# An LSTM cell as one scan over pairs of columns, with token groups copied into one piece and attention reordered

### What does this kernel compute?

```python
# LSTM over the whole sequence, B=16, 512 steps
def step(carry, xp):
    h, c = carry
    gates = xp + h @ W_hh.T
    i, f, g, o = jnp.split(gates, 4, axis=-1)
    c = jax.nn.sigmoid(f) * c + jax.nn.sigmoid(i) * jnp.tanh(g)
    h = jax.nn.sigmoid(o) * jnp.tanh(c)
    return ((h, c), h)
...
# window LSTMs: after two graph convolutions give h
for p in range(1, MAX_SKIP + 1):              # MAX_SKIP = 4
    nw = Tv // p
    wins = h[:, :nw * p, :].reshape(Bv * nw, p, Hd)
    last = _lstm_last(Wih[p - 1], Whh[p - 1], bih[p - 1], bhh[p - 1], wins)
    idx = jnp.arange(nw) * p + (p - 1)
    h = h.at[:, idx, :].set(last.reshape(Bv, nw, Hd))
...
# attention: 4 heads of 32, causal, rotated q and k
scores = jnp.einsum('bhtd,bhsd->bhts', q, k) / jnp.sqrt(jnp.float32(HD))
scores = jnp.where(causal[None, None], scores, jnp.float32(-1e+30))
att = jax.nn.softmax(scores, axis=-1)
y = jnp.einsum('bhts,bhsd->bhtd', att, v).transpose(0, 2, 1, 3).reshape(Bx, Tx, Cx)
x = x + y @ wo.T
```

### What does the change do?

In the LSTM the gate order becomes f, i, g, o, with the widths 64, 16, 16 and 128 columns in place of 128 (i), 64 (f), 16 (g) and 128 (o). The gates f and o share a PSUM bank, and the o matmul waits until ScalarE has read f. VectorE forms f times c while ScalarE is at the other gates, and one scan over 32 columns, in pairs (a zero and f times c; sigmoid(i) and tanh(g)), replaces a product of 32 columns and a sum of 16. The copy of h into the sequence moves behind tanh(c). In the window LSTMs, VectorE copies the tokens of each step into one contiguous piece for p = 3 and p = 4 before they are used. In the attention, projections 2 and 3, the first product with v, the copy of the row sums, and the masks change their places in their engines' order.

```diff
-WIDE = (P, 64, B, P)
+WIDE = (64, B, B, P)
+ORDER = (1, 0, 2, 3)
...
# LSTM, TensorE
-                    gate_step(t, par, s, 0)
-                    gate_step(t, par, s, 1).then_inc(i_f_ready, 1)
+                    gate_step(t, par, s, 0).then_inc(f_ready, 1)
+                    gate_step(t, par, s, 1).then_inc(i_ready, 1)
                     gate_step(t, par, s, 2).then_inc(g_ready, 1)
+                    pe.wait_ge(f_done, t + 1)
                     gate_step(t, par, s, 3).then_inc(o_ready, 1)
# LSTM, ScalarE
-                    a.wait_ge(i_f_ready, t + 1)
-                    a.activation(sig_if[:, :, :],
-                                 IF[par].rearrange("p (g n) -> p g n", g=2)[:, :, cols], ACT.Sigmoid)
+                    a.wait_ge(f_ready, t + 1)
+                    a.activation(sig_f[:, :], FOB[par][:, cols], ACT.Sigmoid).then_inc(f_done, 1)
+                    a.wait_ge(i_ready, t + 1)
+                    a.activation(sig_i[:, :, 1], IB[par][:, cols], ACT.Sigmoid)
                     a.wait_ge(g_ready, t + 1)
-                    a.activation(gc[:, 0, :], GB[par][:, cols], ACT.Tanh).then_inc(if_g_done, 1)
+                    a.activation(g_fc[:, :, 0], GB[par][:, cols], ACT.Tanh).then_inc(i_g_done, 1)
+                    a.wait_ge(o_ready, t + 1)
+                    a.activation(sig_o[:, :], FOB[par][:, CHUNK * B + s * B:CHUNK * B + (s + 1) * B], ACT.Sigmoid)
+                    a.wait_ge(c_done, t + 2)
+                    a.activation(tanh_c[:, :], cell[:, :, 1], ACT.Tanh).then_inc(tanh_c_done, 1)
                     if t:
                         a.activation(seq[:, t, :], hz[:, t % 2, P - B:P], ACT.Copy)
-                    a.wait_ge(o_ready, t + 1)
-                    a.activation(sig_o[:, :], OB[par][:, cols], ACT.Sigmoid)
-                    a.wait_ge(c_done, t + 2)
-                    a.activation(tanh_c[:, :], gc[:, 1, :], ACT.Tanh).then_inc(tanh_c_done, 1)
# LSTM, VectorE
-                    v.wait_ge(if_g_done, t + 1)
-                    v.tensor_tensor(prods[:, :, :], sig_if[:, :, :], gc[:, :, :], ALU.mult)\
-                        .then_inc(prods_done, 1)
-                    v.wait_ge(prods_done, t + 1)
-                    v.tensor_tensor(gc[:, 1, :], prods[:, 0, :], prods[:, 1, :], ALU.add).then_inc(c_done, 1)
+                    v.wait_ge(f_done, t + 1)
+                    v.tensor_tensor(g_fc[:, :, 1], sig_f[:, :], cell[:, :, 1], ALU.mult).then_inc(fc_done, 1)
+                    v.wait_ge(i_g_done, t + 1)
+                    v.wait_ge(fc_done, t + 1)
+                    v.tensor_tensor_scan(flat(cell), flat(sig_i), flat(g_fc), 0.0,
+                                         ALU.mult, ALU.add).then_inc(c_done, 1)
...
# window LSTMs, TensorE (picks = {3: 0, 4: 3})
-                    x = hF[q][:, cols(p, s)]
+                    if p in picks:
+                        pe.wait_ge(pick_done[q].sem, pick_done[q].done(j, picks[p] + s + 1))
+                        x = picked[q][:, s * nw:(s + 1) * nw]
+                    else:
+                        x = hF[q][:, cols(p, s)]
# window LSTMs, VectorE
+                    def pick(q, n, p):
+                        nw = windows(p)
+                        v.wait_ge(h_done[q].sem, h_done[q].done(j, n + 1))
+                        for s in range(p):
+                            v.tensor_copy(picked[q][:, s * nw:(s + 1) * nw], hF[q][:, cols(p, s)])\
+                                .then_inc(pick_done[q].sem, 1)
                     for n, p, s, g0, r0, f0 in steps():
                         for q in range(2):
                             cell_of(q, n, p, s, r0, f0)
                             h_of(q, n, p, s, r0)
+                            if s == p - 1 and p + 1 in picks:
+                                pick(q, n, p + 1)
...
# attention, TensorE, unit u
-                        if nxt and u == 2:
-                            if prev:
-                                pe.wait_ge(x1_ready.sem, x1_ready.done(prev[0]))
-                            project(*nxt, 2)
                         if b is not None:
                             turn(b, q, u, 0)
                             turn(b, q, u, 1)
...
                         if nxt and u == 2:
-                            project(*nxt, 3)
+                            if prev:
+                                pe.wait_ge(x1_ready.sem, x1_ready.done(prev[0]))
+                            project(*nxt, 2)
                         if nxt and u == 3:
                             scores(*nxt, 0)
                         if u == 0 and prev:
                             attend(*prev, U - 1)
-                        elif u and b is not None:
+                        elif u > 1 and b is not None:
                             attend(b, q, u - 1)
                         if b is not None:
                             turn(b, q, u, 2)
                             turn(b, q, u, 3)
+                        if u == 1 and b is not None:
+                            attend(b, q, 0)
                         if nxt and u == 0:
                             project(*nxt, 0)
+                        if nxt and u == 2:
+                            project(*nxt, 3)
# attention, ScalarE
-                        if prev and u == 1:
-                            copy_sums(prev[0])
...
                         exp(b, q, u, 2)
                         copy(b, q, u, 0)
                         exp(b, q, u, 3)
                         copy(b, q, u, 1)
+                        if prev and u == 1:
+                            copy_sums(prev[0])
# attention, VectorE
                             mask(b, q, u + 1, (0, 1))
+                            mask(b, q, u + 1, (2, 3))
+                            peak(b, q, u + 1)
                             if prev and u == 1:
                                 scale(prev[0])
                             if prev and u == 2:
                                 tail(*prev)
                             if nxt and u == 2:
                                 rotate(*nxt, 2)
-                            mask(b, q, u + 1, (2, 3))
-                            peak(b, q, u + 1)
```

More of the change, by code:

```diff
@@ L1408, in lstm @@
         sem = lambda n: ctx.sem("l_" + n)
-        IF, GB, OB = bank[0:2], bank[2:4], bank[4:6]
+        FOB, IB, GB = bank[0:2], bank[2:4], bank[4:6]
         LG, TR = bank[6], bank[7]
@@ L1421, in lstm @@
         hz = sb("hz", [P, 2, 2 * P - B])
-        sig_if, gc = sb("sig_if", [P, 2, B]), sb("gc", [P, 2, B])
-        prods, sig_o, tanh_c = sb("prods", [P, 2, B]), sb("sig_o", [P, B]), sb("tanh_c", [P, B])
+        sig_f, sig_i, cell = sb("sig_f", [P, B]), sb("sig_i", [P, B, 2]), sb("cell", [P, B, 2])
+        g_fc, sig_o, tanh_c = sb("g_fc", [P, B, 2]), sb("sig_o", [P, B]), sb("tanh_c", [P, B])
         wrep, keep = sb("wrep", [P, 2, P]), sb("keep", [P, B, CHUNK])
@@ L1432, in lstm @@
         z_ready, z_turned, seq_ready = sem("z_ready"), sem("z_turned"), sem("seq_ready")
-        i_f_ready, g_ready, o_ready = sem("i_f_ready"), sem("g_ready"), sem("o_ready")
-        if_g_done, tanh_c_done = sem("if_g_done"), sem("tanh_c_done")
-        prods_done, c_done, h_done = sem("prods_done"), sem("c_done"), sem("h_done")
+        f_ready, i_ready, g_ready, o_ready = sem("f_ready"), sem("i_ready"), sem("g_ready"), sem("o_ready")
+        f_done, i_g_done, tanh_c_done = sem("f_done"), sem("i_g_done"), sem("tanh_c_done")
+        fc_done, c_done, h_done = sem("fc_done"), sem("c_done"), sem("h_done")
         logits_ready, l0_ready, sums = sem("logits_ready"), sem("l0_ready"), sem("sums")
@@ L1449, in out_unit @@
             return (2, n) if 0 <= n < B else None
+        flat = lambda a: a[:, :, :].rearrange("p b k -> p (b k)")
         steps_of = lambda e: seq[:, e * CHUNK + 1:(e + 1) * CHUNK + 1, :]
@@ L1457, in gate @@
                 def gate(par, n, c0, c1):
-                    if n < 2:
-                        return IF[par][:, n * CHUNK * B + c0:n * CHUNK * B + c1]
-                    return (GB, OB)[n - 2][par][:, c0:c1]
+                    o = CHUNK * B if n == 3 else 0
+                    return (FOB, IB, GB, FOB)[n][par][:, o + c0:o + c1]
                 def piece(c, n):
@@ L1466, in piece @@
                     o = gate(c % 2, which, k * P, (k + 1) * P)
-                    cols = slice(which * D, (which + 1) * D)
+                    cols = slice(ORDER[which] * D, (ORDER[which] + 1) * D)
                     if kind == 0:
-                        pe.matmul(o, b_sum[:, cols], ones[:, :], start=(k == 0 and which != 1),
+                        pe.matmul(o, b_sum[:, cols], ones[:, :], start=(k == 0 and which != 3),
                                   stop=False, skip_group_check=True)
@@ L1482, in gate_step @@
                     h0 = P - B - (s * B - c0)
-                    return pe.matmul(gate(par, n, c0, c0 + wide), res["W_hhT"][:, n * D:(n + 1) * D],
+                    return pe.matmul(gate(par, n, c0, c0 + wide), res["W_hhT"][:, ORDER[n] * D:(ORDER[n] + 1) * D],
```

(6 more changed lines are left out.)

### Where does the old version spend its time?

One profiled execution on the slowest core, in us unless ns is written; L12 is line 12 of the kernel. 1 busy time (PEld: TensorE's weight loads), 2 busy tenths in 40 slices (PEclk: granted clock), 3 DMA queues, 4 the chain that ended last, 5 costly groups with the idle time before them and its releaser, 6 DMA issues. The chain is left out here.

```text
span 4905.7 us, 83791 instructions
## 1 busy us (share of the span) xinstructions
PE 4549.2 (93%) x28835; PEld 3690.4 (75%) x28835; DVE 2477.6 (51%) x9118; ACT 2025.6 (41%) x5839; POOL 307.0 (6%) x508
## 2 busy tenths in 40 slices
PE   8899988788899999999999989999877779999999
PEld 5688875566677778999999966777644468888888
DVE  3355558677555554444443334444455555555555
ACT  1244434444333333444444424555466643333332
POOL 1000000011000000000000000000022200000000
PEclk9999999999899999999999979999999999999999
DMA  4000000000000000000000000000000000000000
GB/s 148 0 0 0 0 1 0 0 0 0 1 0 0 0 0 1 1 1 1 1 1 1 1 1 0 0 0 0 1 1 0 0 3 5 5 5 5 5 5 7
DMA packets 31656, 24.95 MB, mean 5 GB/s; under 512 B 4250, under 2 KB 28882, under 8 KB 30932
## 3 DMA queue, kind: packets, MB, share of 16 engines
q1 hardware_dynamic: 30052, 20.94, 1.4%
q10 hardware_dynamic: 1392, 1.38, 0.1%
HBM read 18.12 MB, written 4.19 MB: 5 GB/s over the span
## 5 line engine op out<-in xcount | busy, mean ns | idle before, releaser
L703 PEld LDWEIGHTS psum<-r_L_W,m_hF 128*128 128x128 f32 (+1 forms) x6144 | 764.6, 192 | 111.1 <-issue 47.1
L703 PE MATMUL psum<-r_L_W,m_hF 128*128 128x128 f32 (+1 forms) x6144 | 775.8, 276 | 12.3 <-ACT m_hF L764 12.3
L1483 PE MATMUL psum<-l_hz,r_W_hhT 128*128 128x128 f32 (+2 forms) x4096 | 603.7, 288 | 13.9 <-DVE l_hz L1692 8.8
L1483 PEld LDWEIGHTS psum<-l_hz,r_W_hhT 128*128 128x128 f32 x4096 | 505.0, 194 | 91.7 <-DVE l_hz L1692 38.5
L759 ACT ACTIVATE m_gate<-psum 128x512 f32<-128x512 f32 (+1 forms) x384 | 229.4, 597 | 619.3 <-PE psum L192 617.8
L862 DVE SCALAR_TENSOR_TENSOR m_acc<-psum,m_c,m_acc 128x128 f32<-128x128 f32 x1344 | 378.5, 345 | 178.4 <-PE psum L703 171.8
L192 PE MATMUL psum<-m_z_high,m_W_high 128*128 128x512 f32 (+1 forms) x1024 | 437.7, 427 | 29.7 <-DVE m_W_low L830 15.1
L808 DVE TENSOR_TENSOR m_hF<-psum,m_gate 128x512 f32<-128x512 f32 (+1 forms) x384 | 262.5, 689 | 388.2 <-ACT m_gate L759 384.9
L192 PE MATMUL psum<-m_z_high,m_W_low 128*128 128x512 f32 (+1 forms) x1024 | 405.8, 396 | 0.0
L192 PE MATMUL psum<-m_z_low,m_W_high 128*128 128x512 f32 (+1 forms) x1024 | 405.7, 396 | 0.0
L764 ACT ACTIVATE m_hF<-psum,r_L_b 128x512 f32<-128x512 f32 x384 | 252.6, 687 | 336.6 <-PE psum L192 214.0
(11 more groups left out here) (291 smaller groups left out, 7497.1 us busy)
## 6 DMA issues: line engine op xcount, KB each, us to landing
r_X<-in_x SPq DMA_DIRECT2D x16, 256.0 KB, 4.4
out_x<-r_X SPq DMA_DIRECT2D x16, 256.0 KB, 2.2
r_L_W<-in_L_w1T SPq DMA_DIRECT2D x1, 1364.0 KB
r_L_W<-in_L_w3T SPq DMA_DIRECT2D x1, 1364.0 KB
r_adj_t<-in_adj_t ACTq DMA_DIRECT2D x1, 1024.0 KB, 6.2
r_L_W<-in_L_w2T SPq DMA_DIRECT2D x8, 128.0 KB
r_WihT<-in_WihT SPq DMA_DIRECT2D x1, 1024.0 KB
r_WhhT<-in_WhhT SPq DMA_DIRECT2D x1, 1024.0 KB
```

The lines of the kernel that those rows point to most:

```text
L703: ins = pe.matmul(Y[e % 2][:, t * P:(t + 1) * P], hF[e % 2 * C + j][0:size, t * P:(t + 1) * P], w["W2"][0:size, e, j, :], start=(j == 0), ...
L1483: return pe.matmul(gate(par, n, c0, c0 + wide), res["W_hhT"][:, n * D:(n + 1) * D], hz[:, t % 2, h0:h0 + wide], start=False, stop=True, sk ...
```

### How fast was the old version?

| | us |
|---|---|
| time, median of 3 runs | 4903.14 |
| the profiled execution's own time | 4907.63 |
| its span | 4905.7 |
| LSTM stretch 1866 to 2904: length / TensorE busy / ScalarE busy / VectorE busy | 1038.00 / 1023.23 / 469.45 / 400.99 |
| window LSTM stretch 2983 to 3546: the same | 563.00 / 538.49 / 313.27 / 246.14 |
| attention stretch 3557 to 3952: the same | 395.00 / 308.22 / 257.77 / 225.89 |
| first and last start of the LSTM's product on VectorE (L1687, 512 of them) | 1867.9 and 2901.9 |

### What happened to the run time?

New time over old: 0.9825, so faster.

The changed kernel takes 4817.38 us (median, 4816.03 to 4820.78), against 4903.52 us for the kernel before, run beside it: a ratio of 0.9825, 95% interval 0.9808 to 0.9842. That is 86 us less; 90 us were forecast. The profiled execution took 4820.78 us with a span of 4819.0 us.

| stage, and its two marks | before, us | after, us | difference | forecast |
|---|---|---|---|---|
| LSTM, first to last write of h | 1034.1 | 950.6 | -83.5 | -25 |
| window LSTMs, first projection to first scaling in the attention | 576.6 | 525.7 | -50.9 | -55 |
| attention, first mask to last turn | 393.6 | 442.7 | +49.1 | -10 |

The account below looks back on a forecast made before the run. TensorE was taken to set the pace in two of three stages. LSTM 25 us, window LSTMs 55 us and attention 10 us less summed to 90 us, giving 4812 us, range 4740 to 4870.

Parts of the forecast that it names:

- the shorter cell: LSTM: one scan for a product and a sum, perhaps 0.16 us less, in a chain only just matching TensorE's work.
- the narrower i gate: LSTM: i gate cut from 128 to 16 columns, saving TensorE an estimated 0.06 us per step.
- The feared wait of the o gate for f: LSTM, strongest opposing case: o matmul's wait leaves a 0.15 us bubble per step, +75 us; any slowdown had chance 0.04.
- 70 us of shorter matmuls: Window LSTMs: copies give back at most 57 and 30 us of strided reads; 70 counted because neighbours overlap.
- 15 us of new gaps: Window LSTMs: copies behind h, uncovered by the first short steps of a new window length, cost some 15 us.
- this wait: Attention: the output sum's wait before projection 2, 42 us, mostly filled by turns put ahead; stage net 10 us less.
- The second cost: Attention: later row sums hold up projection 1 and all behind; 1 us per sequence (+16 us) in the opposing case.

### Why the total was right and two of its three parts were wrong

The kernel became 86 us faster, from 4903.5 to 4817.4 us, and 4812 us were predicted. The total came out by luck: two misses of opposite sign, 59 us each, cancelled. The measured cause is this sum: the scan and the rest of the LSTM brought 84 us, the contiguous copies in the window LSTMs 51 us, and the new order of the attention took 49 us back.

**The LSTM: wrong step.** The prediction took TensorE for the engine that sets the step, since it was busy 1023 of 1038 us, granted the shorter cell next to nothing, and counted 25 us, mostly from the narrower i gate. No run shows a gain from that gate: the eight weight loads of a step's gates took 0.97 us before and 1.00 us after. The recurrent chain set the step. In both kernels tanh(g) starts 0.88 us after the first weight load. The first sigmoid starts at 0.47 us in place of 0.69 us, but two sigmoids of 0.18 us each now stand ahead of tanh(g) where one of 0.20 us stood, so order and widths moved nothing; the path from tanh(g) to tanh(c) fell from 0.65 to 0.48 us by one scan (225 ns) in place of a product (193 ns) and a sum (174 ns) with a semaphore between them. With product and sum put back in the changed kernel, and all else new, the kernel took 4899.7 us and the LSTM 1030.9 us; with the scan it is 950.6 us, before it was 1034.1 us. The scan is worth 80 of the 84 us. The prediction had its price about right, "perhaps 0.16 us less", and dropped it: 512 x 0.16 = 82 us. The feared wait of the o gate for f cost nothing that shows: with it, and without the scan, the LSTM took 3 us less than before.

What misled was the busy time of matmuls: nearly the same 8030 matmuls at the same clock (0.98) were busy 1023 us in the slow LSTM and 945 us in the fast one. The weight loads told it better: 91% of the stretch before, 98% after. They too took up some waiting: with product and sum put back they counted 964 us, for the work that took 936 us with the scan. The Trainium skill, in Perfetto Trace Analysis, section Identifying the Most-Contended Engine, says that matmul busy time is no good measure of TensorE's headroom, and that it is judged by MFU (the share of peak arithmetic done) and the busy share of the weight loads. These traces agree on the first: the matmuls were busy for 98.6% of the stretch that then became 84 us shorter. Whether TensorE's own work would end the step if the chain became shorter than 1.86 us wasn't tried.

**The window LSTMs: right.** Predicted were 70 us of shorter matmuls, 15 us of new gaps and 55 us net. Measured: busy time of the strided reads fell by 77 us (401 to 283 ns at 128 columns, 395 to 311 ns at 170), 24 us of idle time came up ahead of them, behind the copies and the states, and the stage became 51 us shorter. Without the copies the kernel took 4867.6 us, 50 us more. The Trainium skill, in SBUF — State Buffer, section Door 1: The DMA port swizzle, says that SBUF is read in lines of 16 bytes and that an access that crosses to a new line costs extra unless each line is hit at least twice. The traces agree: a stride of 2 floats, at 256 columns, takes 394 ns where a contiguous operand of that width takes 377 ns, 17 ns more, and strides of 3 and 4 floats cost 84 and 119 ns more than their contiguous neighbours.

**The attention: wrong step.** The next sequence's projections are numbered 0 to 4, and projection 2, the one for k, waits for the output sum: VectorE's sum of x and the output projection of the sequence before. The prediction said that this wait would mostly be filled by the turns put ahead of it, and gave the stage 10 us less; it became 49 us longer. It also took the wait at 42 us, from the weight loads; the matmuls show 30.3 us. It overlooked that the same change moves the output sum itself behind two more masks on VectorE, 1.4 us later in each cycle. So TensorE's wait for it rose from 30.3 to 39.5 us instead of being filled, and the product with v and the turns 2 and 3 now stand behind that wait as they did before. With VectorE's order alone put back the kernel took 4785.1 us, 32 us less; with ScalarE's copy of the row sums put back as well, 4766.4 us, another 19 us; TensorE's new order alone is no loss (the stage took 388.6 us with it and 392.5 us without). The second cost, the late row sums that hold up projection 1, was named in the prediction and then taken as smaller than the gain. Projection 3's late place, a further suspect, is not it: put back, the kernel took 4823.7 us.

Part of the loss goes with TensorE's clock. The stage's granted clock fell from 0.96 to 0.92, with VectorE's order back it was 0.98, and TensorE's busy time was 322 us in the changed kernel and 298 us there. In one cycle of the changed kernel, 2.83 us without TensorE work are followed by 4 us at 0.57 of full speed, so mostly at the lower of its two levels (1.2 GHz); with VectorE's order back, the gap of 1.36 us at that place is followed by 3.8 us at full speed. The length of the gap doesn't decide it alone: in that kernel a gap of 1.50 us, ahead of the next sequence's scores, is followed by 3.2 us at 0.52, and in the kernel before a gap of 2.2 us ahead of projection 2 by 4 us at full speed. What makes the clock fall in one place and not in another stays open. How much of the 49 us the clock alone takes was not separated either: with the two orders put back, waits and clock changed together.

The total alone would not have shown this: the best kernel of these runs, with the LSTM and the copies new and VectorE's and ScalarE's orders in the attention put back, took 4766.4 us, 51 us less than the change as a whole.

### What carries over to other kernels?

In a recurrence, follow one step from its first weight load to the next and add up the chain; if the chain equals the period, an operation taken out of it counts, whatever the matmul busy time says: here 0.17 us less in the chain made the period 0.16 us shorter. How far that goes depends on the other engines; the weight loads now fill 98% of the stretch. When an engine's waiting consumer is moved later, look whether the producer was moved later in its own engine's order by the same change. Forecast a change of several parts stage by stage and check it stage by stage: here a right total hid errors of 59 us in two parts.

### What did the runs show of the hardware that was not expected?

- One scan over 32 columns on VectorE took 225 ns, a product of 32 columns 193 ns and a product of 16 columns 176 ns, so in the chain the scan saved most of one operation and one semaphore hand-over: 0.65 to 0.48 us.
- Between two orders of the attention whose gap ahead of projection 2 is up to 1.4 us in one and up to 2.8 us in the other, the granted TensorE clock of the stage differs by 0.98 to 0.92, and the busy time of the same matmuls by 298.5 to 322.3 us. The kernel before, with up to 2.2 us there, had 0.96. The gap is no sure sign: a gap of 1.50 us elsewhere in the first of these kernels was followed by 3.2 us at 0.52 of full speed, and one of 2.2 us in the kernel before by 4 us at 1.00.
